# Score matmuls on half the rows for each head of a pair, with the keys kept on chip

## The diff under test

The query and key rows of the two heads of a pair now lie in two halves of the partitions, at 0 and at 64: 48 rows of parts and 3 rows for the maximum. A score matmul contracts only 48 or 51 rows of one half. In a step the transposed scores of one head and the scores of the other head's half are issued in turn. The keys of all sequences stay in one buffer in SBUF, written by transfers from SBUF to SBUF, and no zero rows are needed, so the clearing is gone. The value matmuls of two steps are issued in two groups of four. The transfers of queries are two for each part, one for each half; the early ones are shared between the queues of SyncE and ScalarE. The identity and triangular masks come from one iota on GpSimd and comparisons on VectorE. Three of the four chunks of the first layer's keys are split later, and weights of the second layer are loaded later. A call of the reduction across partitions is added at the start of the experts, and an exponential at the start of ScalarE's program.

```diff
-SROW = 2 * DK
-SROWS = SLOTS * SROW
-MROW = P - 2 * 3
+HROW = P // 2
+KROWS = SLOTS * DK
+SROWS = KROWS + 3
...
-        kstack = sb("kstack", [P, RING, 2, PAIRS, S], BF16)
+        kstack = sb("kstack", [P, PAIRS, B * S], BF16)
...
-        kd = [nc.dram_tensor(f"kd{i}", (SROWS, PAIRS, B * S), BF16, kind="Internal").ap() for i in range(2)]
...
+        def keys_dma(eng, L, i, r, tokens, done):
+
+            k = HROW * r + DK * i
+            eng.dma_start(kstack[k:k + DK, :, tokens], kp[HROW * r:HROW * r + HROW, K_SLOT[i], tokens]).then_inc(sm(done), 16)
+
+        def queries_dma(eng, n, i, r):
+
+            k = HROW * r + DK * i
+            eng.dma_start(qstack[k:k + DK, n % RING, :, :], qparts[HROW * r:HROW * r + HROW, n % 2, Q_SLOT[i], :]).then_inc(sm("q_loaded", n % RING), 16)
...
         def prologue_pool(pool):
-            G.memset(ident[:, :], 0.0).then_inc(sm("pool_chain"), 1)
-            chains["pool_chain"] = 1
-            pool.wait_ge(sm("pool_chain"), 1)
-            G.affine_select(out=ident[:, :], in_=ident[:, :], compare_op=ALU.not_equal, fill=1.0, base=0,
-                            pattern=[[-1, P]], channel_multiplier=1).then_inc(sm("ident"), 1)
-            for i in (2, 3):
-                G.memset(kst_f[:, 2048 * i:2048 * i + 2048], 0.0).then_inc(sm("kzero"), 1)
-            for i in range(2):
-                G.memset(qst_f[:, 2048 * i:2048 * i + 2048], 0.0).then_inc(sm("qzero"), 1)
+            G.iota(t2[:, 0:P], [[1, P]], base=0, channel_multiplier=-1, allow_small_or_imprecise_dtypes=True).then_inc(sm("ramp"), 1)
+            G.memset(neg, -1.0).then_inc(sm("neg"), 1)
...
         def prologue_dve(dve):
-            V.memset(neg, -1.0).then_inc(sm("neg"), 1)
-            for i in (0, 1):
-                V.memset(kst_f[:, 2048 * i:2048 * i + 2048], 0.0).then_inc(sm("kzero"), 1)
-            cperm_dve(dve, range(8))
+            dve.wait_ge(sm("ramp"), 1)
+            V.tensor_scalar(ident[:, :], t2[:, 0:P], 0.0, None, ALU.is_equal).then_inc(sm("ident"), 1)
+            V.tensor_scalar(identb[:, :], t2[:, 0:P], 0.0, None, ALU.is_equal).then_inc(sm("ident"), 1)
+            V.tensor_scalar(before[:, :], t2[:, 0:P], 0.0, None, ALU.is_gt).then_inc(sm("ident"), 1)
+            cperm_dve(dve, 0)
...
-                if L == 0 and (b, s) == (-4, 7):
+                if L == 0 and (b, s) == (-4, 2):
                     keys0_dve(dve, 0)
-                if L == 0 and (b, s) == (-3, 5):
-                    cperm_dve(dve, range(8, NT))
-                if L == 0 and (b, s) in ((-3, 6), (-3, 7), (-2, 0)):
-                    keys0_dve(dve, 8 * b + s + 24 - 5)
+                if L == 0 and (b, s) in ((-3, 5), (-3, 6), (-3, 7)):
+                    cperm_dve(dve, s - 4)
+                if L == 0 and (b, s) in ((-1, 1), (-1, 3), (-1, 5)):
+                    keys0_dve(dve, (s + 1) // 2)
...
             for b, s in steps:
-                if ok(b):
-                    n = 8 * b + s
...
-                    for r in range(2):
-                        u = 2 * n + r
...
-                        for t in range(TPB):
-                            last = T.matmul(st_bank[u % 3][:, S * t:S * t + S], kstack[:, b % RING, r, s, P * t:P * t + P],
-                                            qstack[:, b % RING, s, :], start=(t == 0), stop=(t == 1), skip_group_check=True)
-                        last.then_inc(sm("st_done"), 1)
...
+                for k in range(2):
+                    u, v = 16 * b + 2 * s + k, 16 * n + 2 * p + k
...
                     for t in range(TPB):
+                        if ok(b):
+                            g = HROW * k
+                            st = T.matmul(st_bank[u % 3][:, S * t:S * t + S], kstack[g:g + SROWS, s, S * b + P * t:S * b + P * t + P],
+                                          qstack[g:g + SROWS, b % RING, s, :], start=(t == 0), stop=(t == 1), skip_group_check=True)
+                        if ok(n):
+                            g = HROW * (1 - k)
+                            sc_ = T.matmul(a_bank[v % 3][:, S * t:S * t + S], qstack[g:g + KROWS, n % RING, p, P * t:P * t + P],
+                                           kstack[g:g + KROWS, p, S * n:S * n + S], start=(t == 0), stop=(t == 1), skip_group_check=True)
...
+                    if pv:
+                        m, q = pv
...
                         for j in range(4):
                             h = 4 * q + j
-                            last = T.matmul(o_bank[32 * j:32 * j + 32, S * (q // 3):S * (q // 3) + S], vpad[:, n % 2, t, h, :],
-                                            ex[:, (8 * n + 2 * q + j // 2) % 4, j % 2, t, :],
-                                            start=(q in (0, 3) and t == 0), stop=(q in (2, 3) and t == 1), skip_group_check=True)
-                    last.then_inc(sm("pv_done"), 1)
+                            last = T.matmul(o_bank[32 * j:32 * j + 32, S * (q // 3):S * (q // 3) + S], vpad[:, m % 2, k, h, :],
+                                            ex[:, (8 * m + 2 * q + j // 2) % 4, j % 2, k, :],
+                                            start=(q in (0, 3) and k == 0), stop=(q in (2, 3) and k == 1), skip_group_check=True)
...
                 if 12 <= i < 12 + SLOTS:
-                    keys_slot_sp(sp, 1, i - 12, slice(0, B * S), "kd_stored")
...
+                    for r in range(2):
+                        keys_dma(sp, 1, i - 12, r, slice(0, B * S), "k_loaded")
...
         def experts_pool(pool):
+            link(pool, G.memset(warm[:, :], 0.0), "pool_chain")
+            link(pool, G.partition_all_reduce(warm[:, 1:2], warm[:, 0:1], P, bass.bass_isa.ReduceOp.max), "pool_chain")
```

More of the change, by code:

```diff
@@ L183, in perm, with keys0_pe @@
         def perm(ap):
-            return ap.rearrange("a (p r d) -> a d r p", r=2, d=DK)
+            return ap.rearrange("a (p r d) -> a r d p", r=2, d=DK)
         def as_perm(ap):
-            return ap.rearrange("a (d r p) -> a d r p", r=2, d=DK)
+            return ap.rearrange("a (r d p) -> a r d p", r=2, d=DK)
         def flat(ap):
             return ap.rearrange("p a b -> p (a b)")
[L194 to L203, removed]
+        k_bank = [ps[0], ps[1], ps[2], ps[0]]
+        def keys0_pe(pe, c):
+            if c == 0:
+                pe.wait_ge(sm("ident"), 1)
+            if c == 3:
+                pe.wait_ge(sm("d_k", 0), 1)
+                pe.wait_ge(sm("a_k", 0), 1)
+            pe.wait_ge(sm("cperm"), 4 * c + 4)
+            for t in range(4):
+                last = T.transpose(k_bank[c][:, P * t:P * t + P], v1[:, 4 * c + t, :], ident[:, :])
+            last.then_inc(sm("p_k", 0), 1)
         def keys1_pe(pe):
@@ L211, in keys1_pe @@
                 last.then_inc(sm("p_ct"), 1)
-            pe.wait_ge(sm("ld_w"), 16 * 12)
+            pe.wait_ge(sm("ld_w"), 16 * 9)
             for c in range(4):
@@ L220, in keys1_act @@
                 C.copy(ctx_t[:, 512 * c:512 * c + 512], ps[c][:, :]).then_inc(sm("a_ct"), 1)
-            act.wait_ge(sm("ld_w"), 16 * 12)
-            act.wait_ge(sm("kd_stored", 0), 16 * SLOTS)
+            act.wait_ge(sm("ld_w"), 16 * 9)
+            for n in ("k_first", "k_second", "k_rest"):
+                act.wait_ge(sm(n), 32 * SLOTS)
             for c in range(4):
@@ L263, in prologue_sp, with weights1_sp @@
                 sp.dma_start(ctxt[:, 4 * i:4 * i + 4, :], c_v[:, 4 * i:4 * i + 4, :]).then_inc(sm("ld_ctx", i), 16)
+            sp.dma_start(bo[0][:, :], A["L0_xattn_b_out"].partition_broadcast(P)).then_inc(sm("ld_w0"), 16)
+            sp.dma_start(wo[0][:, :], A["w_out_t"]).then_inc(sm("ld_w0"), 16)
+            sp.dma_start(wr[:, :], A["L0_ffn_Wr"]).then_inc(sm("ld_w0"), 16)
             sp.wait_ge(sm("neg"), 1)
-            sp.wait_ge(sm("kzero"), 4)
             for r in range(2):
[L268 to L277, removed]
-            for r in range(2):
-                sp.dma_start(kstack[r:SROWS:2, 0, r, :, :], kd[0][r:SROWS:2, :, 0:S]).then_inc(sm("k_first"), 16)
+                k = HROW * r + KROWS
+                sp.dma_start(kstack[k:k + 3, :, :], neg).then_inc(sm("neg_stored"), 16)
+            sp.wait_ge(sm("a_k", 0), 1)
+            sp.wait_ge(sm("d_k", 0), 1)
+            for i in range(SLOTS):
+                keys_dma(sp, 0, i, 0, slice(0, S), "k_first")
+        def weights1_sp(sp):
+            with nc.allow_non_contiguous_dma(reason="two vectors of 128 elements"):
+                for i, n in enumerate(("b_q", "b_k")):
+                    sp.dma_start(bqk[:, i:i + 1], A[n].unsqueeze(1)).then_inc(sm("ld_w"), 16)
+            for dst, n in ((wq, "w_q"), (wk, "w_k"), (wv, "L1_xattn_W_V"), (wo[1], "L1_xattn_W_O")):
+                sp.dma_start(dst[:, :], A[n]).then_inc(sm("ld_w"), 16)
+            for dst, n in ((bo[1], "L1_xattn_b_O"), (bv, "L1_xattn_b_V")):
+                sp.dma_start(dst[:, :], A[n].partition_broadcast(P)).then_inc(sm("ld_w"), 16)
+            sp.dma_start(w3[:, 2 * FF:3 * FF], A["L1_ffn_w_down"]).then_inc(sm("ld_w"), 16)
         def prologue_act(act):
```

(136 more changed lines are left out.)

72 lines of the change are left out of this document (27 added, 45 removed).

## The computation

```python
x = x + _L0_xattn_ref(_layernorm(x), ctx_1024, ctx_1024, w_out, b_out)
x = x + _L0_ffn_ref(_layernorm(x), Wr, W1, W2)            # top-1 expert of 8, GELU
x = x + _L1_xattn_ref(_layernorm(x), ctx_1024, ctx_1024, W_Q, b_Q, W_K, b_K, ...)
x = x + _L1_ffn_ref(_layernorm(x), w_gate, w_up, w_down)  # quantize and dequantize
...
scores = jnp.einsum('bhqd,bhkd->bhqk', qh, kh) * scale    # scale = 8 ** -0.5
weights = jax.nn.softmax(scores, axis=-1)
out = jnp.einsum('bhqk,bhkd->bhqd', weights, vh)
```

## Where the time went without the edit

| | us |
|---|---|
| median of 3 runs (501.59 to 503.85) | 501.95 |
| span of the profiled execution (its own time is not given apart from the span) | 500.4 |
| TensorE busy, matmuls | 360.4 |
| VectorE busy | 378.9 |
| ScalarE busy | 261.1 |
| GpSimd busy | 159.3 |
| maxima of scores on VectorE, line 642, 256 of them | 172.8 |
| scores on TensorE, lines 742 and 722 | 95.3 and 80.9 |
| values on TensorE, line 755 | 68.5 |

### One profiled run, no edit

The page is one execution under the profiler, slowest core; times in us unless marked ns, Lnnn a source line. Parts: engine busy times, 40 slices in busy tenths (PEclk is TensorE's granted clock), DMA queues, the critical chain, the costliest instruction groups (busy, mean ns, idle before and its releaser), DMA issues.

```text
span 500.4 us, 9468 instructions
## 1 busy us (share of the span) xinstructions
PE 360.4 (72%) x3001; PEld 236.1 (47%) x3001; DVE 378.9 (76%) x1216; ACT 261.1 (52%) x526; POOL 159.3 (32%) x351
## 2 busy tenths in 40 slices
PE   0238999999999548999813889999999815950037
PEld 0112566666665335989701246666665403410037
DVE  7699999999973554574346999999999352789892
ACT  1110477767778126334301067777787712699841
POOL 0832234546553277300073334453432010000000
PEclk9999999999999658999965579999999975985559
DMA  8156343233311012145124113221210000000002
GB/s 220 44 143 236 108 111 96 74 97 108 94 45 60 5 57 61 49 174 191 48 63 107 42 44 79 65 63 52 58 45 2 3 1 0 1 0 0 0 2 84
DMA packets 54175, 34.14 MB, mean 68 GB/s; under 512 B 4950, under 2 KB 51030, under 8 KB 54126
## 3 DMA queue, kind: packets, MB, share of 16 engines
q1 hardware_dynamic: 48862, 29.47, 20.1%
q10 hardware_dynamic: 4240, 1.97, 1.6%
q0 software_dynamic: 1024, 2.10, 1.4%
HBM read 16.26 MB, written 10.49 MB: 53 GB/s over the span
## 4 chain that ended last, share of the span: by engine, by line
PE 47%; DVE 20%; issue 13%; ACT 6%; DMA 5%; POOL 5%; SPq 2%; ACTq 1%; POOLq 0%; DVEq 0%
PE ps L755 10%; PE ps L722 8%; PE ps L742 7%; DVE mx L642 6%; PE ps L995 3%; DMA qstack<-mt 3%; PE ps L1207 3%; PE ps L986 3%; PE ps L1201 3%; DVE am L1116 2%; PE ps L792 2%; DVE kstack L1132 1%; PE ps L780 1%; PE ps L818 1%; PE ps L771 1%
## 5 line engine op out<-in xcount | busy, mean ns | idle before, releaser
L642 DVE TENSOR_REDUCE mx<-ps 128x2 f32<-128x512 f32 x256 | 172.8, 686 | 9.4 <-PE ps L742 9.0
L513 ACT ACTIVATE ex<-ps 128x512 f32<-128x512 f32 x256 | 137.8, 603 | 24.5 <-PE ps L722 23.1
L742 PE MATMUL ps<-kstack,qstack 122*128 122x256 bf16 x512 | 95.3, 302 | 13.1 <-DVE mx L642 8.5
L722 PE MATMUL ps<-qstack,kstack 128*128 128x256 bf16 x512 | 80.9, 279 | 4.7 <-ACT ex L513 3.2
L755 PE MATMUL ps<-ex,vpad 128*32 128x256 f32 x1024 | 68.5, 385 | 0.1
L742 PEld LDWEIGHTS ps<-kstack,qstack 122*128 122x128 bf16 x512 | 45.8, 102 | 45.3 <-DVE mx L642 32.8
L722 PEld LDWEIGHTS ps<-qstack,kstack 128*128 128x128 bf16 x512 | 46.5, 100 | 23.7 <-ACT ex L513 11.6
L1207 PE MATMUL ps<-w3t,kstack 128*128 128x128 f32 x96 | 13.2, 309 | 39.0 <-ACT kstack L1088 39.0
L755 PEld LDWEIGHTS ps<-ex,vpad 128*32 128x32 f32 x1024 | 26.7, 109 | 24.8 <-issue 11.1
L490 POOL TENSOR_SCALAR xn<-x,nw,nmr 128x128 f32<-128x128 f32 x32 | 14.1, 447 | 57.4 <-DVE nmr L604 57.1
L1207 PEld LDWEIGHTS ps<-w3t,kstack 128*128 128x128 f32 x96 | 13.0, 224 | 39.9 <-ACT kstack L1088 39.9
(11 more groups left out here) (189 smaller groups left out, 628.0 us busy)
## 6 DMA issues: line engine op xcount, KB each, us to landing
kstack<-kd SPq DMA_DIRECT2D x32, 192.0 KB, 3.0
qstack<-qparts SPq DMA_DIRECT2D x96, 64.0 KB, 2.6
w<-in_L_ffn_W SPq DMA_DIRECT2D x16, 256.0 KB, 3.1
kd<-c SPq DMA_DIRECT2D x6, 512.0 KB, 2.7
kd<-c SPq DMA_DIRECT2D x6, 384.0 KB, 3.6
ot<-xs_d SPq DMA_DIRECT2D x23, 64.0 KB, 1.8
ys_d<-on SPq DMA_DIRECT2D x23, 64.0 KB, 1.6
ctxt<-in_ctx SPq DMA_DIRECT2D x4, 256.0 KB, 6.3
```

The costliest lines, as they stand in the source:

```text
L513: C.activation(ex[:, n % 4, r, :, :], st_bank[u % 3][:, :].rearrange("p (k q) -> p k q", k=2), ACT.Exp, scale=ISQ).then_inc(sm("exp_done"), 1)
L642: V.reduce_max(mx[:, n % 2, :, r, p], a_bank[u % 3][:, :].rearrange("q (t k) -> q t k", t=2), AX.X).then_inc(sm("red_done"), 1)
L722: last = T.matmul(st_bank[u % 3][:, S * t:S * t + S], kstack[:, b % RING, r, s, P * t:P * t + P], qstack[:, b % RING, s, :], start=(t == 0 ...
L742: last = T.matmul(a_bank[u % 3][:, S * t:S * t + S], qstack[0:MROW, n % RING, p, P * t:P * t + P], kstack[0:MROW, n % RING, r, p, :], star ...
```

## Measured

The edit cost 24.7% of the run time.

The changed kernel took 627.09 us (median of 4 runs, 623.77 to 634.51) against 501.77 us before (500.31 to 503.85): a ratio of 1.247, 95% interval 1.242 to 1.253. It is 125 us slower.

A forecast was written before the change was run, and what follows sets the result against it. It took TensorE to set the pace in both attention layers, with VectorE close behind and limiting the gain. From 502 us it took 12, 10 and 5 and added 2, giving 477 us, 80% between 462 and 490.

The forecast's parts named there:

- may cost 2 us: Between the experts and in query loading: six more key transfers on SyncE, and queries on twelve transfers instead of six, cost 2 us.
- the trip through DRAM: At the start: removing the keys' trip and the clearing, with loads on two queues, brings the first maximum 10 to 18 us earlier.
- 12 us from the steady stretches: Loaded stretches of both attention layers: overlapping halves gain about 6% over some 95 us of each layer, 12 us.
- the idle share: Loaded attention stretches: VectorE's work is unchanged, so its idle 9 to 11% bounds the gain.
- The 0.6 us a step: Attention steps: if the two groups of four score matmuls overlap, each step loses up to 0.6 us of TensorE time.
- 10 us from an earlier start: Start of the kernel: first maximum 10 to 18 us earlier, counted as 10 because some 7 us of VectorE key work moves later.
- 5 us from an early all-reduce: Last block's first reduction across partitions: an early call of the same operation removes nearly all of a 5.15 us wait.
- The way to the other side: Attention steps: halves don't overlap and mode changes empty the array, costing 38 us against 15 gained, about 525 us; slower overall 0.05.

## Review

### Why the prediction was wrong

The forecast was 477 us, the kernel took 627. The main cause is a step that the forecast booked as two microseconds: it said that more key transfers and queries on twelve transfers instead of six "may cost 2 us". These transfers made the kernel slower, in two ways. In place of the 2 us: with the keys sent through DRAM again and half of the query transfers left out, the profiled execution took 534.9 us instead of 624.9, so 90 of the 125 us went with them.

First, to put the two heads of a pair into separate halves, the change copies keys from 64 partitions to 8 within SBUF, 192 or 256 KB at a time. Those copies ran at little over half of the DMA share (0.51 to 0.57) and 71 to 79 GB/s, and in the same queue a transfer of maxima landed after 23.88 us and three expert stores after 15 to 18 us each, where the median store took 1.5. With the keys sent through DRAM instead, the stretch to the first exponential and the one across the experts lost 54 us together (86.5 to 66.2 and 152.4 to 118.9). With the same copies made to 16 partitions instead of 8 the DMA share rose to 1.04, and the two stretches lost 37 us; the rest of the 54 went only when the keys left SBUF. The forecast looked at the trip through DRAM as a cost to be removed and not at the shape of what replaced it.

Second, each query copy became two, twelve issues a sequence on SyncE where there were six. At 0.61 to 0.67 us each they took 7.9 us, and they lie between the query's evacuation and the scores that let the next query be computed: a loop of 20.4 us a sequence in layer 2, where the kernel before needed 14.1 with six issues in 4.93 us. By these rows the added issues are some 3 of the 6.3 us, and the slower clock told below is about as much again (estimates). With half of those issues moved to ScalarE's queue the exponentials of layer 2 took 115.9 us instead of 141.5. With half of them left out, on top of keys through DRAM, the two attention stretches took 115.0 and 112.3 us, 34 less than in the changed kernel (120.0 and 141.5).

Third, and as a consequence, TensorE's clock fell after the wait. Windows of the changed kernel in layer 2 (busy us of PE, PEld, DVE, ACT, POOL, granted clock, DMA share, GB/s):

```profile
437.00:439.00 2.00, 1.76 (x22) 0.53 (x18) 1.97 (x8) 1.19 (x2) 0.63 (x4) 1.00 0.21 55
439.00:441.00 2.00, 0.15 (x2) 0.00 (x0) 1.67 (x6) 0.37 (x1) 0.29 (x1) 1.00 0.20 50
441.00:443.00 2.00, 0.15 (x2) 0.16 (x4) 0.00 (x0) 0.00 (x0) 0.78 (x3) 0.87 0.09 20
443.00:445.00 2.00, 2.00 (x14) 1.31 (x12) 1.43 (x4) 1.09 (x2) 0.00 (x0) 0.50 0.00 0
...
447.00:449.00 2.00, 2.00 (x18) 0.79 (x18) 0.76 (x2) 0.96 (x2) 0.00 (x0) 0.50 0.00 0
449.00:451.00 2.00, 2.00 (x28) 0.62 (x24) 1.91 (x5) 1.85 (x4) 0.00 (x0) 0.92 0.02 6
```

After some 4 us with 0.30 us of matmuls the engine comes back at 0.50, the lower level of 1.2 GHz, and stays there for about 6 us. In the chain eight value matmuls take 1.01 us there and 0.57 us once the clock is back. That some 3 us of each loop are this is an estimate from these rows.

Point by point, the forecast's other terms:

- 12 us from the steady stretches, bounded by a VectorE that seemed idle 9 to 11% of the time there. The halves did overlap: two score matmuls start at the same time and pairs follow in 0.12 us. But with keys through DRAM and half the query copies left out, six sequences of layer 2 took 14.07 us each against 14.08 before, and the five of them at full or nearly full clock 14.1 against 14.3: some 0.2 us a sequence, about 3 us over both layers if layer 1 gained as much (an estimate), not 12. The step that failed is the idle share: the two windows it was read from (100 to 150 and 340 to 390 us) run past the last maxima of their layers, which end at 146.3 and 384.2 us. Over six whole sequences before the change (286.0 to 370.5 us) VectorE was busy 80.38 of 84.50 us, 95%, as much as it gets with the overlap (80.76 of 84.40). TensorE gained less than was booked, too. The 0.6 us a step was the length of a group of four scores, but one group already started 0.43 us after the other (121.51 and 121.94 us in the kernel before), so less could be saved. In the run with keys through DRAM and half the query copies left out, a step with values took 1.79 us (355.26 to 357.05) where it took 1.97 before (331.04 to 333.01), and one without 0.61 against 0.88, because the values now come in two groups of eight at 0.57 us instead of sixteen at 1.00, with a gap of about 0.1 us behind each four scores. The Trainium skill's "TensorEngine Tiling (Array Packing)", under key properties, says that changing the tiling mode drains the engine; the gaps agree, but nothing here isolates them.
- 10 us from an earlier start. The first maximum came at 33.47 instead of 37.81 us, 4.3 us earlier. GpSimd's first operation still waited 8.54 us (11.88 before), and 18 issues of keys and queries on each of two queues, about 0.7 us each, filled the time from 16 to 31 us. On ScalarE the second query's evacuation stood behind them, at 30.99 us, and the first maximum behind that, although the first score had begun at 28.8 us. The gain was lost again before the first exponential, which came at 86.5 instead of 54.6 us.
- 5 us from an early all-reduce. The last block's first all-reduce still waited 5.26 us, against 5.15 before. The early call, 300 us ahead, left nothing behind that helped.
- The way to the other side that was named, halves that don't overlap and emptying at each change of mode, did not set the time, though its 525 us lay on the right side. The halves overlapped, and with gaps of about 0.1 us at a change a step became shorter, not longer.

The sums: of the 124.5 us between the two profiled executions, sending keys through DRAM and leaving out half of the queries took away 54.3 (to the first exponential, and the experts) and 34.2 (the exponentials of both layers), and 1.5 elsewhere. The other 34.5 us stay in that kernel: 11.0 before the first exponential, 7.2 and 4.2 in the exponentials, 8.2 across the experts, 3.9 in the rest. The order of the queues at the start, the doubled transfers of maxima (a landing of 2.2 us, with 15% of the chain through layer 1 of that run) and the granted clock at the ends of the layers are likely, but were not isolated. By the times of four executions of that kernel (524.11 to 548.63 us) between 78 and 103 of the 125 us are accounted for.

### What to carry to other kernels

When a layout for one engine is changed, list the transfers that build it: how many partitions each side has, how many issues a queue makes in a round, and what must be in place by when. A copy within SBUF into a few partitions can be slower than a trip through DRAM over many, and what stands behind it in the queue waits: here up to 23.88 us for 12 KB. Count the time from the event that starts a round of issues to the one that needs the last of them, before counting on an engine's gain; and read the next engine's busy share over whole rounds, not over a window that runs past their end.

### What the runs showed of the hardware

- The same bytes in the same pieces moved at 79 GB/s into 8 partitions and at 139 GB/s into 16, with a DMA share of 0.51 and 1.04; a piece of 4 KB took 592 and 551 ns, and 159 ns in the kernel before, where the keys went to DRAM (medians).
- Score matmuls on rows 0 to 63 and 64 to 127 overlap without being issued in turn: two on one half and then two on the other started the next group after 0.23 us, where four full-row ones needed 0.43.
- A call of the reduction across partitions 300 us ahead did not spare the later one its wait of 5.26 us.
- After about 4 us with nearly no matmuls TensorE was granted 0.50 instead of 1.00, and ran about 6 us so while fully busy.
